# Encoder and gated FFN on eight cores: identity built on GpSimd, loads reordered, the fold and the first keys ahead of tile 1

## The chip, the cores and the metric

The kernel runs on all eight NeuronCores of one Trainium2 chip. Each core works on one sequence of the batch (1024 tokens of 128 features) with the same program, and no core speaks to another. A core has five engines with queues of their own: TensorE (PE, matmuls into PSUM), VectorE (DVE), ScalarE (ACT), GpSimd (POOL) and SyncE (SP, which issues most transfers here). They wait for each other through semaphores. The metric is the device time of the slowest core in microseconds.

## The reference

x is (8, 1024, 128), one sequence a core. The first half is an encoder of four layers with linear attention, inside a layer norm and a residual; the second half a gated network with ternary weights, likewise.

```python
x = math.sqrt(d) * layernorm(x_in) + sinusoidal_pos_emb(t, d)
for i in range(4):
    h = layernorm(x) * ln1_s[i] + ln1_b[i]
    q, k, v = h @ Wq[i] + bq[i], h @ Wk[i] + bk[i], h @ Wv[i] + bv[i]
    qp, kp = elu(q) + 1, elu(k) + 1              # 16 heads of 8
    attn = (qp @ (kp^T v)) / (qp @ sum(kp))      # per head
    x = x + attn @ Wo[i] + bo[i]
    h = layernorm(x) * ln2_s[i] + ln2_b[i]
    x = x + relu(h @ W1[i] + b1[i]) @ W2[i] + b2[i]
x = x_in + layernorm(layernorm(x) * lnf_s + lnf_b)
h = silu((n @ w1.T) * s1) * ((n @ w2.T) * s2)    # n = layernorm(x)
h = gelu((h @ h1) * t1); h = gelu((h @ h2) * t2)
x = x + layernorm((h @ w3.T) * s3)
```

## The kernel before, in words

The state is held as features by tokens in `xc` (128 partitions, 1024 columns), in two tiles of 512 tokens, each of two segments of 256. The program is written out by hand: each engine has one list of steps (the blocks at the end of the kernel), and that order is the order of execution; there is no scheduler. A step is a small function that waits for its semaphores and issues its instructions.

**The head.** For each segment VectorE takes statistics of the tokens (`dve_stats0`, L224, and `dve_aggregate0`, L231), ScalarE makes the scale out of the variance with a logarithm and an exponential (`act_rs0`, L409 and L411), VectorE normalises (`dve_norm0`, L239), TensorE transposes against the identity (`pe_transpose0`, L553), and VectorE adds the position embedding (`dve_embed`, L247) into `xc`. Before that TensorE runs filler matmuls on a tile of ones (`pe_warm_up`, L547).

**A layer norm inside a layer.** ScalarE squares (`act_square`, L431), TensorE sums over the features by a matmul with ones (`pe_var`, L588), ScalarE takes logarithm and exponential (L450, L455), and VectorE multiplies, once rounded to the matmul's format (`dve_hi`, L313, into `hhi`) and once in full (`dve_full`, L323, into `hf`); the difference of the two, `hlo`, comes from GpSimd for most segments (`lo`, L330).

**The fold.** Scale and bias of the layer norm are folded into the weights: `folds` makes a small matrix out of `rowdiff` (an identity with a last row of -1), `pe_fold` multiplies the weights with it (L576; part 0 is q, k, v, part 1 is W1), `dve_fold_add` adds the bias row `br` (L290) after `dve_plus` has added one to its row 127 (L282). ScalarE rounds the result (`act_qkv_hi`, L416, into `whi`) and the remainder goes to `wlo` (for layer 0 by `dve_qkv_lo`, L524; elsewhere by GpSimd, L519). GpSimd centres W2 and Wo (`pool_centre`) from row sums that VectorE takes (`dve_row_sums`, L297).

**Keys and values.** `pe_kv_hi` (L605, L606) and `pe_kv_lo` (L614) fill a bank per segment; ScalarE exponentiates (`act_key`, L461) and copies (`act_value`, L467), VectorE finishes (`dve_kp`, L340; `dve_qp`, L346, for the queries), TensorE sums over all tokens (`pe_kvsum`, L647), and VectorE masks that sum by heads into `kbc` and `kvm` (`dve_kv_masks`, L352 and L353). Everything of the attention behind that needs the sum over all tokens.

**Constants.** One array from the host, `consts`, holds identity, head mask, `rowdiff` and centring matrix side by side; ScalarE's queue loads it into `cst`. The embedding is loaded whole on SP's queue behind both tiles of x, and the weights of layer 0 (first `wall` transfer: q, k, v and W1, 448 KB; second: W2 and Wo) behind it. GpSimd clears `br`, `hhi` and `hlo` first of all.

Of the kernel before, what the change touches and what calls it, by code (L numbers as in the profile page):

```python
# [73 lines left out]
def encoder_ffn(nc, x, consts, embed, wpack, vecs, brow, fpack, out):  # L74
    with ExitStack() as ctx:
# [10 lines left out]
        ones = sb("ones", [P, P])  # L86
# [14 lines left out]
        ident, mask, rowdiff, centre = (cst[:, c:c + P] for c in (CI, CM, CR, CC))  # L101
# [176 lines left out]
        def dve_plus(l):  # L278

            dve = nc.vector  # L280
            dve.wait_ge(br_in[l], 16)
            dve.tensor_scalar(br[:, l % 2, 0:2 * D], br[:, l % 2, 0:2 * D], ident[:, P - 1:P], None, ALU.add).then_inc(plus_done, 1)  # L282
# [1209 lines left out]
```

## Time and profile before

| | us |
|---|---|
| median of 3 executions | 196.96 (196.91 to 198.23) |
| the profiled execution as a whole | 197.41 |
| its span on the slowest core (core 7) | 195.6 |
| spans of the eight cores | 191.5 to 195.6 |
| TensorE busy | 175.3 (90% of the span) |
| VectorE, ScalarE, GpSimd busy | 143.1, 126.0, 72.8 |

The span runs from a core's first instruction to its last; the whole execution has some more around it. Times in the rows below are in microseconds from the span's start of the core that is named, and a row's second number is how long the instruction, or the group of instructions merged into the row, took. Idle time before a row stands in brackets with what ended it.

### The profile page before, as it was taken

What the parts mean: (1) busy time and instruction counts of PE and PEld (TensorE: products, weight loads), DVE (VectorE), ACT (ScalarE), POOL (GpSimd) and SP (SyncE); (2) the same over time, 40 slices, a digit from 0 to 9 for tenths busy, and PEclk for the clock granted to TensorE, in tenths of its full rate; (3) what the DMA queues carried; (4) which work ended last, traced back from release to release, by engine and by line L of the source; (5) the groups of instructions that cost most, each with busy time, mean ns of one, the idle gap of its engine ahead of it and who ended that gap; (6) DMA issues with size and microseconds to landing.
All of it is one profiled execution on the core that took longest, in us unless ns stands there. A gap on an engine that the chain in (4) does not pass through costs nothing.

```text
span 195.6 us, 3057 instructions; the slowest of 8 cores (191.5 to 195.6 us)
## 1 busy us (share of the span) xinstructions
PE 175.3 (90%) x954; PEld 144.7 (74%) x954; DVE 143.1 (73%) x374; ACT 126.0 (64%) x308; POOL 72.8 (37%) x95
## 2 busy tenths in 40 slices
PE   7259989999999999999999899999399989999970
PEld 7139876988878878878888767899277667888850
DVE  1648887898888898888889877979629655555264
ACT  2234857776796766795887777646236179998561
POOL 8032542735674654575566437000307120000020
PEclk9757999999999999999999999999859999999999
DMA  4999305000004000000000000000000000000012
GB/s 104 275 310 348 150 3 163 1 0 3 0 5 157 5 0 0 0 2 3 0 0 0 5 0 0 0 3 2 3 3 3 0 0 2 0 3 0 0 38 69
DMA packets 2618, 8.13 MB, mean 42 GB/s; under 512 B 420, under 2 KB 932, under 8 KB 2472
## 3 DMA queue, kind: packets, MB, share of 16 engines
q1 hardware_dynamic: 2312, 7.62, 12.3%
q10 hardware_dynamic: 288, 0.28, 0.8%
q8 instruction: 10, 0.16, 0.3%
q14 instruction: 8, 0.07, 0.1%
HBM read 7.38 MB, written 0.52 MB: 40 GB/s over the span
## 4 chain that ended last, share of the span: by engine, by line
PE 60%; DVE 21%; ACT 6%; DMA 5%; issue 4%; POOL 1%; DVEq 0%; SPq 0%; ACTq 0%; POOLq 0%
PE bank L866 8%; PE bank L588 8%; PE bank L869 8%; DMA wall<-wpack 5%; DVE alo L379 5%; PE bank L576 4%; PE bank L673 4%; PE bank L656 3%; PE bank L647 3%; PE bank L695 3%; PE bank L696 2%; PE bank L622 2%; PE bank L620 2%; PE bank L621 2%; PE bank L704 2%
## 5 line engine op out<-in xcount | busy, mean ns | idle before, releaser
L330 POOL TENSOR_TENSOR hlo<-hf,hhi 127x256 fp32r<-127x256 f32 x28 | 20.5, 741 | 18.7 <-DVE hf L323 17.9
L588 PE MATMUL bank<-sq,ones 128*128 128x256 f32 x64 | 20.0, 413 | 1.5 <-DVE fold L276 1.0
L519 POOL TENSOR_TENSOR wlo<-wall,whi 128x512 fp32r<-128x512 f32 (+1 forms) x11 | 13.3, 1208 | 19.5 <-ACT whi L416 19.5
L450 ACT ACTIVATE bank<-bank 128x256 f32<-128x256 f32 x32 | 11.7, 365 | 12.9 <-PE bank L588 12.5
L379 DVE SCALAR_TENSOR_TENSOR alo<-bank,ahi 128x512 fp32r<-128x512 f32 x32 | 19.4, 678 | 0.0
L492 ACT ACTIVATE ahi<-bank 128x512 fp32r<-128x512 f32 x32 | 16.5, 603 | 3.6 <-PE bank L704 3.6
L313 DVE TENSOR_TENSOR hhi<-xc,bank 127x256 fp32r<-127x256 f32 x32 | 13.4, 418 | 7.2 <-ACT bank L455 6.8
L866 PE MATMUL bank<-ahi,fhi 128*128 128x512 f32 x40 | 16.0, 400 | 1.5 <-DVE g L905 0.8
L695 PE MATMUL bank<-hhi,whi 128*128 128x256 f32 x64 | 17.2, 304 | 0.1
L431 ACT ACTIVATE sq<-xc 128x256 f32<-128x256 f32 x27 | 11.0, 415 | 9.7 <-DVE xc L385 6.3
L620 PE MATMUL bank<-ahi,whi 128*128 128x256 f32 (+1 forms) x48 | 16.5, 343 | 0.5 <-DVE alo L379 0.5
L869 PE MATMUL bank<-alo,fhi 128*128 128x512 f32 x40 | 15.6, 391 | 0.0
L696 PE MATMUL bank<-hhi,wlo 128*128 128x256 f32 x64 | 15.6, 280 | 0.0
L622 PE MATMUL bank<-alo,whi 128*128 128x256 f32 (+1 forms) x48 | 15.3, 318 | 0.0
L621 PE MATMUL bank<-ahi,wlo 128*128 128x256 f32 (+1 forms) x48 | 15.3, 318 | 0.0
L588 PEld LDWEIGHTS bank<-sq,ones 128*128 128x128 f32 x64 | 10.7, 197 | 4.9 <-ACT sq L431 3.5
L540 POOL TENSOR_TENSOR flo<-fw,fhi 128x512 fp32r<-128x512 f32 x11 | 13.8, 1278 | 0.0
L955 ACT ACTIVATE g<-bank,vec 128x512 f32<-128x512 f32 x16 | 11.5, 720 | 3.3 <-PE bank L869 3.2
L695 PEld LDWEIGHTS bank<-hhi,whi 128*128 128x128 f32 x64 | 12.0, 188 | 1.5 <-DVE hf L323 0.8
L866 PE MATMUL bank<-ghi,fhi 128*128 128x512 f32 x32 | 12.6, 395 | 0.0
L869 PE MATMUL bank<-glo,fhi 128*128 128x512 f32 x32 | 12.6, 392 | 0.0
L455 ACT ACTIVATE bank<-bank 128x256 f32<-128x256 f32 x32 | 11.9, 373 | 0.6
(154 smaller groups left out, 492.2 us busy)
## 6 DMA issues: line engine op xcount, KB each, us to landing
fw<-fpack SPq DMA_DIRECT2D x1, 2816.0 KB, 19.1
wall<-wpack SPq DMA_DIRECT2D x4, 448.0 KB, 7.1
wall<-wpack SPq DMA_DIRECT2D x4, 320.0 KB, 7.5
xt<-x SPq DMA_DIRECT2D x2, 256.0 KB, 4.7
emb<-embed SPq DMA_DIRECT2D x1, 512.0 KB, 7.8
out<-ob SPq DMA_DIRECT2D x4, 128.0 KB, 1.9
cst<-consts ACTq DMA_DIRECT2D x1, 256.0 KB, 6.6
br<-brow SPq DMA_DIRECT2D x4, 3.5 KB
```

Of the source, the lines that this page charges most:

```text
L330: engine.tensor_tensor(feats(hlo)[:, seg(s)], product, feats(hhi)[:, seg(s)], ALU.subtract).then_inc(lo_done[s], 1)
L379: dve.scalar_tensor_tensor(alo[:, m, tile(t)], bank(4 * t + m), 0.0, ahi[:, m, tile(t)], ALU.max, ALU.subtract).then_inc(rlo_done, 1)
L492: act.activation(ahi[:, m, tile(t)], bank(4 * t + m), ACT.Relu).then_inc(rhi_done, 1)
L540: pool.tensor_tensor(flo[:, w], fw[:, w], fhi[:, w], ALU.subtract).then_inc(flo_done, 1)
L588: pe.matmul(rstd(j, s), ones[:, :], sq[:, seg(s)], start=True, stop=True).then_inc(var_done, 1)
L620: pe.matmul(out_ap, lhi, rhi, start=start, stop=False)
L621: pe.matmul(out_ap, llo, rhi, start=False, stop=False)
L622: return pe.matmul(out_ap, lhi, rlo, start=False, stop=stop)
L695: pe.matmul(o, whi[:, l % 2, w1_cols(m)], hhi[:, seg(s)], start=s % SPT == 0, stop=False)
L696: pe.matmul(o, wlo[:, l % 2, w1_cols(m)], hhi[:, seg(s)], start=False, stop=False)
L866: pe.matmul(out_ap, fhi[:, w], xh, start=start, stop=False)
L869: return pe.matmul(out_ap, fhi[:, w], xl, start=False, stop=stop)
```

## The change

The host's constants shrink to head mask and centring matrix. The identity (`eye`) and `rowdiff` (`diff`) are made on GpSimd by two selects from the tile of ones. The three clears (`br` in two halves, `hhi`, `hlo`) move from GpSimd to VectorE, ahead of its first statistics. On SP's queue the order is now tile 0 of x, weights of q, k, v of layer 0, bias row, half the embedding, tile 1 of x, the other half, W1, W2 and Wo, constants, and then the weights of layer 1. ScalarE makes the folds of layer 0, GpSimd adds the one to `br` and makes `wlo` of layer 0's q, k, v. TensorE folds ahead of the transposes, with 13 more fillers between its first steps, and has the keys of segment 0 ahead of the variance of segment 2; the fold of W1 and its add, the row sums and the small constants come later.

```diff
+        def pool_eye():
+            pool = nc.gpsimd
+            pool.wait_ge(ones_set, 1)
+            pool.affine_select(ident, ones[:, :], [[-1, P]], ALU.is_equal, 0.0, base=0, channel_multiplier=1).then_inc(eye_set, 1)
+            pool.wait_ge(eye_set, 1)
+            pool.affine_select(rowdiff, ident, [[0, P]], ALU.not_equal, -1.0, base=1 - P, channel_multiplier=1).then_inc(eye_set, 1)
+        def act_folds0():
+            act = nc.scalar
+            act.wait_ge(eye_set, 2)
+            act.wait_ge(vec_in, 16)
+            for fold, s, b in ((fold1, VS1, VB1), (fold2, VS2, VB2)):
+                act.activation(fold[:, 0, 0:P - 1], rowdiff[:, 0:P - 1], ACT.Identity, scale=vec[:, s:s + 1])
+                act.activation(fold[:, 0, P - 1:P], vec[:, b:b + 1], ACT.Copy).then_inc(fold_in, 1)
...
-                for t in range(TILES):
-                    sp.dma_start(xt[...], x[...]).then_inc(x_in[t], 16)
-                sp.dma_start(emb[:, :], embed).then_inc(emb_in, 16)
+                load_x(0)
+                sp.dma_start(wall[:, 0, 0:OW1], wpack[:, 0:OW1]).then_inc(wq_in, 16)
                 sp.wait_ge(br_set, 1)
                 load_bias(0)
+                load_embed(0)
+                load_x(1)
+                load_embed(1)
                 load_weights(0)
+                sp.dma_start(cst[:, :], consts).then_inc(cst_in, 16)
+                load_weights(1)
+                sp.wait_ge(br_set, 2)
                 load_bias(1)
-                load_weights(1)
...
-                pool.memset(br[:, :, :], 0.0).then_inc(br_set, 1)
+                pool_eye()
                 pool.memset(v[:, :, D:D + 2], 1.0).then_inc(v_set, 1)
-                pool.memset(hhi[:, :].bitcast(F32), 1.0).then_inc(set_done, 1)
-                pool.memset(hlo[:, :].bitcast(F32), 0.0).then_inc(set_done, 1)
...
                 pool_final_shift()
-                pool.wait_ge(cst_in, 16)
+                plus(pool, 0)
+                pool_qkv_lo(0)
                 folds(pool, 1)
...
-                act.dma_start(cst[:, :], consts).then_inc(cst_in, 16)
...
                 pe_warm_up(WARM_UP, HEAD_WARM)
-                pe.wait_ge(cst_in, 16)
+                pe.wait_ge(eye_set, 1)
+                pe_fold(0, 0)
+                pe_warm_up(3, HEAD_WARM)
                 pe_transpose0(0)
                 pe_transpose0(1)
+                pe_warm_up(4, HEAD_WARM)
                 pe_var(0, 0)
-                pe_fold(0, 0)
                 pe_var(0, 1)
+                pe_warm_up(6, HEAD_WARM)
                 pe_transpose0(2)
                 pe_transpose0(3)
-                pe_constants()
-                pe_fold(0, 1)
                 for l in range(L):
+                    if l == 0:
+                        pe_kv_hi(0, 0)
                     pe_var(2 * l, 2)
```

VectorE at the start of the program, before:

```order
L224 BN_STATS st<-xt 128x6 x4
L231 BN_AGGR mv<-st 128x2 x4
L224 BN_STATS st<-xt 128x6 x2
L239 TENSOR_SCALAR qp<-xt,mv,rs 128x128 x4
L224 BN_STATS st<-xt 128x6 x2
L231 BN_AGGR mv<-st 128x2 x4
L247 TENSOR_TENSOR xc<-bank,emb 128x256
```

and now:

```order
L1255 MEMSET br 128x896
L1256 MEMSET hhi 128x1024
L1257 MEMSET hlo 128x1024
L1258 MEMSET br 128x896
L222 BN_STATS st<-xt 128x6 x4
L229 BN_AGGR mv<-st 128x2 x4
L237 TENSOR_SCALAR qp<-xt,mv,rs 128x128 x4
L297 TENSOR_TENSOR wall<-bank,br 128x384
L244 TENSOR_TENSOR xc<-bank,emb 128x256 x2
L222 BN_STATS st<-xt 128x6 x4
L229 BN_AGGR mv<-st 128x2 x4
L237 TENSOR_SCALAR qp<-xt,mv,rs 128x128 x4
```

Four clears stand first; tile 0 is normalised, the fold added and tile 0 embedded before the first statistics of tile 1 (the normalised tokens lie in `qp`).

ScalarE after its table load, before:

```order
L409 ACTIVATE rs<-mv 128x2 [waits ag0]
L411 ACTIVATE rs<-rs 128x2 [waits ln0]
L431 ACTIVATE sq<-xc 128x256 [waits x_ready0]
L431 ACTIVATE sq<-xc 128x256 [waits x_ready1]
L450 ACTIVATE bank<-bank 128x256 [waits var_done,set_done]
L455 ACTIVATE bank<-bank 128x256 [waits ln_done]
L416 ACTIVATE whi<-wall 128x384 [waits fold_done]
```

(four such pairs of L409 and L411 stand ahead of the squares) and now:

```order
L428 ACTIVATE fold<-diff,vec 128x127 [waits vec_in,eye_set]
L429 ACTIVATE fold<-vec 128x1
L428 ACTIVATE fold<-diff,vec 128x127
L429 ACTIVATE fold<-vec 128x1
L418 ACTIVATE rs<-mv 128x2 [waits ag0]
L420 ACTIVATE rs<-rs 128x2 [waits ln0]
L418 ACTIVATE rs<-mv 128x2 [waits ag0]
L420 ACTIVATE rs<-rs 128x2 [waits ln0]
L434 ACTIVATE whi<-wall 128x384 [waits fold_done]
L449 ACTIVATE sq<-xc 128x256 [waits x_ready0]
L449 ACTIVATE sq<-xc 128x256 [waits x_ready1]
L468 ACTIVATE bank<-bank 128x256 [waits var_done]
```

The folds, with their wait for GpSimd's `diff`, stand ahead of the scales, and the rounding of the weights ahead of the squares.

VectorE from the last segment's `hhi` of layer 0 to `kbc`, before:

```order
L313 TENSOR_TENSOR hhi<-xc,bank 127x256
L320 TENSOR_TENSOR bank<-xc,bank 127x256
L330 TENSOR_TENSOR hlo<-bank,hhi 127x256
L340 SCALAR_TENSOR_TENSOR kp<-kp,bank 128x256 x2
L346 SCALAR_TENSOR_TENSOR qp<-qp,bank 128x512
L282 TENSOR_SCALAR br<-br,cst 128x256
L340 SCALAR_TENSOR_TENSOR kp<-kp,bank 128x256 x2
L346 SCALAR_TENSOR_TENSOR qp<-qp,bank 128x512
L352 TENSOR_TENSOR kbc<-cst,bank 128x128
```

and now:

```order
L320 TENSOR_TENSOR hhi<-xc,bank 127x256
L327 TENSOR_TENSOR bank<-xc,bank 127x256
L337 TENSOR_TENSOR hlo<-bank,hhi 127x256
L297 TENSOR_TENSOR wall<-bank,br 128x512
L347 SCALAR_TENSOR_TENSOR kp<-kp,bank 128x256 x2
L353 SCALAR_TENSOR_TENSOR qp<-qp,bank 128x512
L289 TENSOR_SCALAR br<-br,eye 128x256
L304 TENSOR_REDUCE rsum<-wall 128x5
L347 SCALAR_TENSOR_TENSOR kp<-kp,bank 128x256 x2
L353 SCALAR_TENSOR_TENSOR qp<-qp,bank 128x512
L361 TENSOR_TENSOR kbc<-cst,bank 128x128
```

The add of W1's fold (L297) and the row sums (L304) stand in this stretch now; before, they stood ahead of it, between the segments.

## Rows read from the trace of the kernel before

**Rows 1.** Spans of two cores and their mean granted clock.

```profile
core 2: 193.7 us, clock 0.964
core 7: 195.6 us, clock 0.955
```

**Rows 2.** Timeline of core 7, the head: start, us, engine, line, output and inputs.

```profile
0.98 4.09 PE L547 MATMUL bank<-ones 128*128 128x128 f32 x22 [0.98 <-POOL ones L1073]
...
4.19 0.88 DVE L224 BATCH_NORM_STATS2 st<-xt 128x6 f32<-128x128 f32 x4 [4.19 <-DMA xt<-x]
...
5.48 0.20 ACT L411 ACTIVATE rs<-rs 128x2 f32<-128x2 f32 x1
...
7.18 0.49 DVE L224 BATCH_NORM_STATS2 st<-xt 128x6 f32<-128x128 f32 x2 [1.84 <-DMA xt<-x]
7.59 1.10 DVE L239 TENSOR_SCALAR qp<-xt,mv,rs 128x128 f32<-128x128 f32 x4
...
8.32 1.11 PE L553 MATMUL bank<-cst,qp 128*128 128x128 f32 x4 [3.24 <-DVE qp L239]
```

**Rows 3.** Timeline of core 7, from the weights' landing to segment 2.

```profile
13.39 1.65 PE L576 MATMUL bank<-wall,fold 128*128 128x192 f32 x4 [1.78 <-DMA wall<-wpack]
...
15.08 0.56 DVE L290 TENSOR_TENSOR wall<-bank,br 128x384 f32<-128x384 f32 x1 [2.92 <-PE bank L576]
...
15.67 0.52 ACT L416 ACTIVATE whi<-wall 128x384 fp32r<-128x384 f32 x1 [3.19 <-DVE wall L290]
...
20.01 0.42 DVE L313 TENSOR_TENSOR hhi<-xc,bank 127x256 fp32r<-127x256 f32 x1 [0.48 <-ACT bank L455]
```

**Rows 4.** Chain of waits of core 7: start, us, what.

```profile
2.83 10.51 DMA wall<-wpack
...
20.14 0.45 PE bank L588 x2
20.61 0.37 ACT bank L450
```

**Rows 5.** Timeline of core 7, from segment 3 to `kbc`.

```profile
21.58 0.42 DVE L313 TENSOR_TENSOR hhi<-xc,bank 127x256 fp32r<-127x256 f32 x1
...
24.02 1.27 POOL L519 TENSOR_TENSOR wlo<-wall,whi 128x512 fp32r<-128x512 f32 x1 [0.82 <-ACT whi L416]
24.04 1.40 DVE L282 TENSOR_SCALAR br<-br,cst 128x256 f32<-128x256 f32 x1
...
27.02 0.29 DVE L352 TENSOR_TENSOR kbc<-cst,bank 128x128 f32<-128x128 f32 x1 [0.33 <-PE bank L647]
```

**Rows 6.** Timeline of core 2, its first statistics and its `kbc`.

```profile
6.37 0.87 DVE L224 BATCH_NORM_STATS2 st<-xt 128x6 f32<-128x128 f32 x4 [6.37 <-DMA xt<-x]
...
25.24 0.29 DVE L352 TENSOR_TENSOR kbc<-cst,bank 128x128 f32<-128x128 f32 x1 [0.33 <-PE bank L647]
```

**Rows 7.** Stretches of core 7: busy us by engine, granted clock, DMA share, GB/s.

```profile
6.00:7.00 1.00, 0.00 (x0) 0.00 (x0) 0.00 (x0) 0.01 (x1) 0.00 (x0) 1.00 0.93 334
7.00:8.00 1.00, 0.00 (x0) 0.00 (x0) 0.82 (x4) 0.00 (x0) 0.00 (x0) 0.65 1.04 338
12.00:13.00 1.00, 0.00 (x0) 0.00 (x0) 0.16 (x1) 0.45 (x2) 0.21 (x2) 0.50 0.96 320
```

**Rows 8.** Groups of core 7 by shape: busy us, mean ns, idle before.

```profile
L346 DVE SCALAR_TENSOR_TENSOR qp<-qp,bank 128x512 f32<-128x512 f32 x2 | 1.4, 677 | 0.0
...
L275 DVE TENSOR_SCALAR fold<-cst,vec 128x127 f32<-128x127 f32 x2 | 0.5, 275 | 0.0
...
L254 POOL TENSOR_SCALAR kbc<-ones,vec 128x128 f32<-128x128 f32 x1 | 0.6, 619 | 0.1
```

**Rows 9.** DMA issues of core 7: count, KB each, us from issue to landing.

```profile
emb<-embed SPq DMA_DIRECT2D x1, 512.0 KB, 7.8
cst<-consts ACTq DMA_DIRECT2D x1, 256.0 KB, 6.6
```

**Rows 10.** Core 7: line L282 (ns min/median/max), and normalising of tile 1.

```profile
L282 DVE TENSOR_SCALAR br<-br,cst x4: 338/340/1401, 10.3 to 67.5; 128x256 f32<-128x256 f32 x4
...
10.91 1.25 DVE L239 TENSOR_SCALAR qp<-xt,mv,rs 128x128 f32<-128x128 f32 x4
```

More of the change, by code:

```diff
@@ L85, in encoder_ffn @@
         cst = sb("cst", [P, CCOLS])
-        ones = sb("ones", [P, P])
+        ones, eye, diff = sb("ones", [P, P]), sb("eye", [P, P]), sb("diff", [P, P])
         vec = sb("vec", [P, VCOLS])
@@ L100, in encoder_ffn @@
         lomax = sb("lomax", [P, FSLOTS])
-        ident, mask, rowdiff, centre = (cst[:, c:c + P] for c in (CI, CM, CR, CC))
+        ident, rowdiff = eye[:, :], diff[:, :]
+        mask, centre = cst[:, CM:CM + P], cst[:, CC:CC + P]
         lay = ExitStack()
@@ L135, in encoder_ffn @@
         wa_in, wb_in, br_in = ([sem(f"{n}{l}") for l in range(L)] for n in ("wa_in", "wb_in", "br_in"))
-        cst_in, vec_in, emb_in, fw_in = sems("cst_in vec_in emb_in fw_in")
+        cst_in, eye_set, vec_in, wq_in, fw_in = sems("cst_in eye_set vec_in wq_in fw_in")
+        emb_in = [sem(f"emb_in{t}") for t in range(TILES)]
         set_done, br_set, v_set, ones_set, f_const = sems("set_done br_set v_set ones_set f_const")
@@ L276, in folds, with plus @@
                 engine.tensor_copy(fold[:, l % 2, P - 1:P], vec[:, b + l:b + l + 1]).then_inc(fold_in, 1)
[L278 to L282, printed above, removed]
+        def plus(engine, l):
+            engine.wait_ge(br_in[l], 16)
+            engine.wait_ge(eye_set, 1)
+            engine.tensor_scalar(br[:, l % 2, 0:2 * D], br[:, l % 2, 0:2 * D], ident[:, P - 1:P], None, ALU.add).then_inc(plus_done, 1)
         def dve_fold_add(l, n):
@@ L540, in pool_f_lo, with pe_warm_up @@
                 pool.tensor_tensor(flo[:, w], fw[:, w], fhi[:, w], ALU.subtract).then_inc(flo_done, 1)
-        def pe_warm_up(n):
+        def pe_warm_up(n, k=WARM):
             for _ in range(n):
-                nc.tensor.matmul(bank(WARM)[:, 0:P], ones[:, :], ones[:, :], start=True, stop=True)
+                nc.tensor.matmul(bank(k)[:, 0:P], ones[:, :], ones[:, :], start=True, stop=True)
         def pe_transpose0(s):
@@ L566, in pe_fold @@
             half = (w.stop - w.start) // 2
-            pe.wait_ge(wa_in[l], 16)
+            pe.wait_ge(wq_in if l == 0 and n == 0 else wa_in[l], 16)
             pe.wait_ge(fold_in, 2 * l + n + 1)
@@ L1115, in _ @@
                 act.dma_start(vec[:, :], vecs).then_inc(vec_in, 16)
-                act.dma_start(cst[:, :], consts).then_inc(cst_in, 16)
                 act.preload_act_table_set("natural_log_exp_and_others")
-                for s in range(SEGS):
-                    act_rs0(s)
+                act_folds0()
+                act_rs0(0)
+                act_rs0(1)
+                act_qkv_hi(0)
                 act_square(0, 0)
                 act_square(0, 1)
-                act.wait_ge(set_done, 2)
                 act_ln_var(0, 0)
@@ L1148, in _ @@
                     act_q(l, 1)
+                    if l == 0:
+                        act_constants()
                     act_w2_hi(l)
@@ L1228, in _ @@
             def _(dve):
+                dve.memset(br[:, 0, :], 0.0).then_inc(br_set, 1)
+                dve.memset(hhi[:, :].bitcast(F32), 1.0).then_inc(set_done, 1)
+                dve.memset(hlo[:, :].bitcast(F32), 0.0).then_inc(set_done, 1)
+                dve.memset(br[:, 1, :], 0.0).then_inc(br_set, 1)
                 dve_stats0(0)
@@ L1283, in _ @@
                     if l == 0:
-                        dve_plus(1)
+                        plus(dve, 1)
+                        dve_row_sums(0)
                     dve_kp(l, 2)
@@ L1308, in _ @@
                         folds(dve, l + 2)
-                        dve_plus(l + 2)
+                        plus(dve, l + 2)
                     dve_low_max(new[1:] if l == L - 1 else new[1:2])
```

86 lines of the change are left out of this document (45 added, 41 removed).

## Prediction, made before the changed kernel ran

> **What bounds the kernel now.** I read the spans of the cores first, then the timeline of the slowest one, and compared where the cores part. The slowest core takes 195.6 us, core 2 takes 193.7 [rows 1]; the execution as a whole took 197.41, so 1.81 us lie outside the span, and it stands 0.45 above the median of 196.96. A landmark splits the kernel: VectorE's first write of `kbc`, when the keys and values of layer 0 have been summed. It starts at 27.02 on core 7 [rows 5] and at 25.24 on core 2 [rows 6]. What follows takes 195.6 - 27.02 = 168.6 and 193.7 - 25.24 = 168.5 us: nothing that the change touches lies there. So the question is only how early `kbc` can start.
>
> Ahead of it the chain of waits begins with the transfer of the first weights, 10.51 us from its issue at 2.83 [rows 4]; TensorE folds at 13.39 when they land, VectorE adds at 15.08, ScalarE rounds at 15.67 [rows 3]. Meanwhile the first tile of x is there at 4.19, its scale is ready at 5.48 + 0.20 = 5.68, yet VectorE normalises only at 7.59, since statistics of tile 1 are queued ahead and wait for their transfer until 7.18; the transposes follow at 8.32 [rows 2]. TensorE had nothing after its filler matmuls (0.98 to 5.07 [rows 2]); its granted clock fell in the slice 7 to 8 (1.00, then 0.65, and 0.50 at 12 [rows 7]; full speed is 2.4 GHz and half is 1.2), and everything up to the first keys ran at half speed.
>
> **The change, part by part,** on core 7's clock.
>
> Memsets. VectorE now clears `br`, `hhi` and `hlo`: 896 + 1024 + 1024 + 896 = 3840 elements ahead of its first statistics. The trace has no VectorE memset. Bounds: 512 columns take 677 ns [rows 8] and 256 take 420 [rows 3], so 1.0 ns a column at the slow rate; where both sides lie in SBUF and one tensor is read, 256 take 338 [rows 10] and 127 take 275 [rows 8], so 0.49 at the fast rate. That is 3.9 or 1.9 us, and 0.3 for four starts. I take the slow end, since nothing says that a memset belongs to the fast forms. From 0.8, VectorE is free at 5.0 (or 3.0). x lands at 4.19, so this costs 0.8 us, or nothing. The Trainium skill (VectorE: DVE Perf Modes, Zero memsets can be issued as uint32) says that a memset takes one cycle per element whatever the type; at its 0.96 GHz that would be 4.0 us by that page, while at the fast rate the sum would be 0.8 shorter.
>
> Identity on GpSimd. `eye` and `diff` are two new selects of 128x128 from 1.0 on. Their nearest row is 0.62 us for 128x128 on GpSimd [rows 8]; a longer custom instruction is possible. With 0.6 to 1.3 each, `diff` is there by 3.6 at the latest. ScalarE then makes the folds: two of 127 columns, between 0.20 for 2 columns [rows 2] and 0.52 for 384 [rows 3], so 0.3 each, with two single columns 0.9 in all. They stand **ahead** of the first scales in ScalarE's order, which are due at 5.0 + 1.05 = 6.05. Free if `diff` and `vec` are there by 5.1.
>
> First transfers. `wall` for q, k, v (192 KB) is second in SP's queue. What stood there, tile 1 of x (256 KB), landed by 7.18 [rows 2] although `cst` moved beside it and landed 6.6 after its issue, at 7.8 [rows 9]. So 4.5 to 7.2; I take 5.6, by the share of bytes. The fold (1.65 cold [rows 3], half of that at full clock) is done by 6.5, at worst 8.1, and is due at 7.6 below. The first half of the embedding completes 0.73 MB, and 0.8 MB had landed at 7.8: due 8.15. Tile 1 completes 0.99 MB; between 0.8 at 7.8 and 1.3 at 9.44 (issue at 1.64, 7.8 to landing [rows 9]) that is 8.4: due 9.0. All hidden, with 0.3 to 0.6 us to spare. `cst` is used only near `kbc`.
>
> Chain of tile 0. Statistics begin at 5.0, normalising 5.68 - 4.19 = 1.5 later, 6.5, and its four take 1.10 [rows 2]: 7.6. Fold add 0.56 [rows 3]: 8.15. Two embedding adds of 0.42: 9.0. ScalarE: rounding 8.2 to 8.7 (0.52 [rows 3]), two squares to 9.5; variance 0.45 and logarithm 0.37 [rows 4] end at 10.0, the exponential at 10.4. Then the scales of tile 1 follow, 0.2 an operation: the first pair ends at 10.9. VectorE waits for it, normalises tile 1 until 12.0, makes `hhi` and `hf` of segment 0, and embeds segment 2 at 12.7. GpSimd's rounding remainder is ready before 10 and releases the first keys at 12.4.
>
> Segments 2 and 3. From that embedding: add 0.42, variance 0.45, logarithm 0.37, square and exponential of the same 256 columns on ScalarE 0.4 each, and five handovers of 0.04: `hhi` of segment 2 at 15.0. Before it was 20.01 [rows 3]. Segment 3 comes 21.58 - 20.01 = 1.57 later [rows 3, 5]: 16.5.
>
> Last stretch. Before, `kbc` comes 27.02 - 21.58 = 5.44 after that [rows 5]. VectorE sets this stretch, and two steps now stand in it that used to lie in gaps: the add of the second fold (512 columns, 0.68 as in [rows 8]) and the row sums (640 columns at 1.0 ns and a start, 0.8). On the other side, `br` plus one took 1.40 at 24.04, having begun 0.02 behind a GpSimd remainder of 1.27 [rows 5]; its other executions take 0.34 [rows 10]. That remainder now waits for the centring, and that for the row sums, which come after this operation, so it can't be beside it: -1.06. Net 0.68 + 0.81 - 1.06 = +0.43 or, rounded, 0.4. The constants' two matmuls move to a gap of TensorE's, their copies to ScalarE, which was idle there. `kbc`: 16.5 + 5.44 + 0.43 = 22.4 (rounded).
>
> Sum: core 7 gains 27.02 - 22.4 = 4.6, and ends at 22.4 + 168.6 = 191.0. But the time is that of the slowest core. Core 2 got x only at 6.37 [rows 6]; no reordering helps that, and all follows 1.37 later: 23.8 + 168.5 = 192.3. With 1.81 outside and 0.45 off to stand beside the median: **193.6 us** with such a late core, 192.4 without. I take the first: one of eight cores in the one execution shown had it, and three executions agreed within 0.7%.
>
> **Rivals.**
> A. **TensorE's clock still falls.** For it: on a late core TensorE idles from 5.1 to 7.4, and before, the clock fell during an idle stretch of 3.3 us (5.07 to 8.32 [rows 2]). At half speed four passes took 1.11 us [rows 2], so the six fillers (twelve passes) ahead of tile 1's transposes take some 3 us and end at 13.1, where the transposes are due at 11.5: +1.6, **195.2**. Against: on a punctual core the fold, the transposes and 13 new fillers leave no idle stretch above 0.6. 20%.
> B. **Memsets at the fast rate and no late core.** `kbc` at 21.6: **191.6**. 10%.
> C. **GpSimd's new work blocks normalising.** `br` plus one moved to GpSimd, about 1.2 us for 256 columns, and waits for its row of `br` behind the weights. If it starts at 6.4, VectorE's normalising stands behind it as `br` did at 24.04 [rows 5]: up to +1.1, **194.7**. Against: normalising beside GpSimd's folds took 1.25 instead of 1.10 [rows 2, 10], 0.15 more only. The Trainium skill (SBUF — State Buffer, Who interferes with whom) states that whoever issues first gets the shared port pair for the whole instruction and the other fully blocks. By that rule, it is 1.1; by the row of 1.25, 0.15. 10%, and late transfers, which cost about as much, are in it.
> D. **The selects are slow, and it ends slower.** ScalarE's scales wait behind the folds, these behind `diff`. On the late core nothing is lost up to 5.1 + 1.4 = 6.5; the gain of 3.4 is gone at `diff` = 9.9, that is with 4.4 us a select, and the kernel is over 1% slower from 11.9. With 5.5 each: 12.0, so 5.5 later, **199.1**. Against: 0.62 for a plain GpSimd operation of this size. 5%.
> E. **Nothing gained**: another core-wide limit, such as a later GpSimd chain (centring, then two remainders of 1.27) reaching into the attention: **196.5**. GpSimd is free at about 25.5, and its squares are wanted 4.5 after `kbc`, at 27. 5%.
>
> **Numbers.** The forecast has 50%, A to E as given. A difference of 1% (below 195.0, above 198.9) is what a measurement can tell here. Faster: nearly all of the forecast, B, and half of A and C: 0.73; slower: D, 0.05; the rest 0.22. The range must hold 80%: from 191.8, which takes in no late core and a part of B, to 196.3, which takes in A, C and a late transfer on top.
>
> **What would show it.** VectorE's first statistics at 5.0 on punctual cores, not at 4.2; `diff` before 4; normalising at 6.5; first keys at 12.4; `hhi` of segments 2 and 3 at 15.0 and 16.5; `br` plus one at 0.34 in layer 0; `kbc` at 22.4, and 168.5 behind it unchanged; granted clock 1.00 from 5 on. A select above 2 us, a granted clock of 0.5 between 8 and 14, or a stretch behind `kbc` longer than 169 would make the forecast wrong.

## The result

The changed kernel takes **194.0 us** (median of 6 runs, 193.7 to 195.4), the kernel before, run beside it, 197.1 (196.9 to 198.2): a ratio of 0.9845, 95% interval 0.9813 to 0.9876, so 1.2 to 1.9% faster. A second series of the same kernel gave 193.85 us and 0.9821 (0.9781 to 0.9861). The forecast was 193.6, its range 191.8 to 196.3. The execution that was profiled is the slowest of its six, 195.4 us with a span of 193.7.

Spans of two cores in the profile after, the slowest and the fastest (they answer to [rows 1]):

```profile
core 4: 193.7 us, clock 0.991
...
core 5: 189.8 us, clock 0.989
```

The mean granted clock is 0.981 to 0.991 over the eight cores, where it was 0.955 to 0.981. Timeline of core 5, a punctual core (its x is there before VectorE is done with the clears), from the span's start to `kbc` (start, us, engine, line, operation, output and inputs; the bracket is idle time before and what ended it). It answers to [rows 2, 3, 5]:

```profile
1.05 0.81 DVE L1255 MEMSET br<- 128x896 f32 x1 [1.05 <-PEq L1517]
2.02 0.91 DVE L1256 MEMSET hhi<- 128x1024 f32 x1 [0.16 <-issue]
...
4.86 0.81 DVE L222 BATCH_NORM_STATS2 st<-xt 128x6 f32<-128x128 f32 x4
...
6.33 1.11 DVE L237 TENSOR_SCALAR qp<-xt,mv,rs 128x128 f32<-128x128 f32 x4 [0.38 <-ACT rs L420]
7.36 0.55 DVE L297 TENSOR_TENSOR wall<-bank,br 128x384 f32<-128x384 f32 x1
...
10.71 1.12 DVE L237 TENSOR_SCALAR qp<-xt,mv,rs 128x128 f32<-128x128 f32 x4 [1.08 <-ACT rs L420]
...
15.06 0.42 DVE L320 TENSOR_TENSOR hhi<-xc,bank 127x256 fp32r<-127x256 f32 x1 [1.25 <-ACT bank L473]
...
16.52 0.42 DVE L320 TENSOR_TENSOR hhi<-xc,bank 127x256 fp32r<-127x256 f32 x1 [0.70 <-ACT bank L473]
...
19.58 0.35 DVE L289 TENSOR_SCALAR br<-br,eye 128x256 f32<-128x256 f32 x1
19.84 0.82 DVE L304 TENSOR_REDUCE rsum<-wall 128x5 f32<-128x640 f32 x1
...
22.23 0.29 DVE L361 TENSOR_TENSOR kbc<-cst,bank 128x128 f32<-128x128 f32 x1 [0.33 <-PE bank L657]
```

The same core on GpSimd, ScalarE and TensorE:

```profile
1.51 0.29 POOL L267 TENSOR_SCALAR_AFFINE_SELECT diff<-eye 128x128 f32<-128x128 f32 x1
...
4.25 0.40 ACT L428 ACTIVATE fold<-diff,vec 128x127 f32<-128x127 f32 x1 [1.73 <-DMA vec<-vecs]
...
5.59 0.89 PE L589 MATMUL bank<-wall,fold 128*128 128x192 f32 x4
...
6.99 0.95 PE L565 MATMUL bank<-eye,qp 128*128 128x128 f32 x4
```

The reader is to see three things. The wait for the weights, with which the chain of before began [rows 4], is gone: the fold's matmuls start at 5.59 (13.39 before [rows 3]) and take 0.89 us instead of 1.65. Tile 0 is normalised at 6.33, not 7.59 [rows 2]. And `kbc` starts at 22.23, where core 7 had 27.02 and core 2 had 25.24 [rows 5, 6] (23.8 to 27.0 over the eight cores before). Five of the eight cores look like this (22.2 to 22.4), and a sixth, core 3, whose fold starts only at 7.09, has 23.3. The other two got x and the vectors late; this is core 4:

```profile
6.53 0.87 DVE L222 BATCH_NORM_STATS2 st<-xt 128x6 f32<-128x128 f32 x4 [1.59 <-DMA xt<-x]
6.78 0.40 ACT L428 ACTIVATE fold<-diff,vec 128x127 f32<-128x127 f32 x1 [4.28 <-DMA vec<-vecs]
...
23.96 0.29 DVE L361 TENSOR_TENSOR kbc<-cst,bank 128x128 f32<-128x128 f32 x1 [0.33 <-PE bank L657]
```

The granted clock over the span in 40 slices (9 is 90% or more), core 7 of the kernel before and then core 4 of the changed one. It now stays at the high level through the head. The other dip, at the start of the gated network at about 140 us, stands in both:

```profile
PEclk9757999999999999999999999999859999999999
```

```profile
PEclk9999999999999999999999999999879999999999
```

### The profile page after: what moved, and what is told of

The parts are those of the page before. It is cut to its first block, busy times and chain, and to the rows that moved or that the text cites. A ratio compares the mean times of both kernels' runs of the same rounds, so it can differ in the third digit from the quotient of the medians.

```text
span 193.7 us, 3123 instructions; the slowest of 8 cores (189.8 to 193.7 us)
## 1 busy us (share of the span) xinstructions
PE 176.4 (91%) x980; PEld 145.7 (75%) x980; DVE 144.5 (75%) x370; ACT 127.0 (66%) x314; POOL 71.9 (37%) x96
## 4 chain that ended last, share of the span: by engine, by line
PE 62%; DVE 21%; ACT 7%; issue 4%; DMA 3%; POOL 0%; DVEq 0%; ACTq 0%
PE bank L878 8%; PE bank L601 8%; PE bank L881 8%; DVE alo L388 5%; PE bank L685 4%; PE bank L589 3%; PE bank L657 3%; PE bank L666 3%; DMA vec<-vecs 3%; PE bank L707 3%; PE bank L708 2%; PE bank L632 2%; PE bank L631 2%; PE bank L630 2%; PE bank L624 2%
## 5 line engine op out<-in xcount | busy, mean ns | idle before, releaser
L537 POOL TENSOR_TENSOR wlo<-wall,whi 128x512 fp32r<-128x512 f32 (+1 forms) x12 | 14.3, 1193 | 19.9 <-ACT whi L434 19.9
L601 PE MATMUL bank<-sq,ones 128*128 128x256 f32 x64 | 19.0, 399 | 1.0 <-ACT sq L449 0.8
L468 ACT ACTIVATE bank<-bank 128x256 f32<-128x256 f32 x32 | 11.7, 365 | 12.2 <-PE bank L601 11.8
L510 ACT ACTIVATE ahi<-bank 128x512 fp32r<-128x512 f32 x32 | 16.5, 604 | 3.6 <-PE bank L716 3.6
L449 ACT ACTIVATE sq<-xc 128x256 f32<-128x256 f32 x27 | 10.9, 414 | 9.9 <-DVE xc L394 6.3
L630 PE MATMUL bank<-ahi,whi 128*128 128x256 f32 (+1 forms) x48 | 16.5, 343 | 0.5 <-DVE alo L388 0.5
L601 PEld LDWEIGHTS bank<-sq,ones 128*128 128x128 f32 x64 | 10.2, 188 | 4.6 <-ACT sq L449 3.2
L559 PE MATMUL bank<-ones 128*128 128x128 f32 x72 | 11.5, 322 | 1.1 <-POOL ones L1098 1.1
```

Of the source, the lines that this page charges most:

```text
L510: act.activation(ahi[:, m, tile(t)], bank(4 * t + m), ACT.Relu).then_inc(rhi_done, 1)
L537: pool.tensor_tensor(wlo[:, l % 2, cols], wall[:, l % 2, cols], whi[:, l % 2, cols], ALU.subtract).then_inc(done, 1)
L601: pe.matmul(rstd(j, s), ones[:, :], sq[:, seg(s)], start=True, stop=True).then_inc(var_done, 1)
L630: pe.matmul(out_ap, lhi, rhi, start=start, stop=False)
```

## The experiments

Every kernel below is an edit of the changed one. "kbc" is the start of VectorE's first write of it in the profiled execution, over the eight cores; the changed kernel has 22.2 to 24.0.

| kernel | us (median) | ratio to before (95%) | kbc |
|---|---|---|---|
| changed | 194.0 | 0.9845 (0.9813 to 0.9876) | 22.2 to 24.0 |
| changed, second series | 193.85 | 0.9821 (0.9781 to 0.9861) | 22.2 to 23.3 |
| clears_pool | 194.5 | 0.9811 (0.9776 to 0.9845) | 21.9 to 23.9 |
| loads_old | 200.3 | 1.0112 (1.0075 to 1.0149) | 27.2 to 30.1 |
| no_fillers | 195.45 | 0.9837 (0.9788 to 0.9885) | 22.7 to 25.1 |
| eye_loaded | 198.6 | 1.0029 (1.0000 to 1.0058) | 24.5 to 29.3 |
| select_late5 | 194.8 | 0.9864 (0.9800 to 0.9929) | 23.4 to 24.7 |
| select_late9 | 199.5 | 1.0110 (1.0044 to 1.0176) | 27.9 to 28.9 |
| late9_warm | 198.3 | 1.0044 (1.0016 to 1.0072) | 26.9 to 27.3 |
| stats_old | 196.6 | 0.9938 (0.9902 to 0.9974) | 24.1 to 25.5 |
| scales_first | 193.4 | 0.9796 (0.9732 to 0.9859) | 21.6 to 23.0 |
| sums_early | 194.0 | 0.9827 (0.9778 to 0.9875) | 22.3 to 23.3 |
| all_better | 193.2 | 0.9789 (0.9751 to 0.9828) | 21.0 to 22.5 |

The kernel before took 197.1, 197.9, 198.1 and 197.6 us in the four series, so only ratios are compared between series.

**Are the clears on VectorE a cost?** clears_pool gives `hhi` and `hlo` back to GpSimd.

```
 pool.memset(v[:, :, D:D + 2], 1.0)
+pool.memset(hhi[:, :].bitcast(F32), 1.0)
+pool.memset(hlo[:, :].bitcast(F32), 0.0)
...
-dve.memset(hhi[:, :].bitcast(F32), 1.0)
-dve.memset(hlo[:, :].bitcast(F32), 0.0)
```

> The changed kernel with the clears of hhi and hlo back on GpSimd (behind the two selects); the two of br stay on VectorE. My theory: a core whose tile of x comes at 4 us is held by the clears (first statistics at 4.86 in the changed kernel), a core whose tile comes at 6.5 isn't, and the late core sets the time. Then first statistics at 4.0 to 4.3 and kbc at 21.5 on punctual cores, 6.5 and 23.9 on late ones, and a time of 193.8 to 194.1. Rival: the clears cost every execution their 0.8 us, since most executions have no late core: 193.2.

Statistics started at 3.75 to 4.19 on four cores instead of 4.86, but `kbc` came at 21.9 to 22.5 there, not at the 21.5 that I had expected: at most 0.4 sooner, as the folded weights became the last to come (on core 3 the fold starts at 5.71, when normalising has begun at 5.39); a core with late x stayed at 23.9. The ratio's interval overlaps the changed kernel's. So the clears cost at most 0.4 us on a punctual core and nothing that the time of eight cores shows.

**Which part carries the gain?** loads_old puts the first transfers into their old order: both tiles of x and the embedding ahead of the bias and the first weights.

```
 load_x(0)
-sp.dma_start(wall[:, 0, 0:OW1], wpack[:, 0:OW1])
-...load_bias(0), load_embed(0)
 load_x(1)
+load_embed(0)
 load_embed(1)
+...load_bias(0)
+sp.dma_start(wall[:, 0, 0:OW1], wpack[:, 0:OW1])
```

> The changed kernel with the first transfers in the old order: both tiles of x, the embedding (in two halves), the bias row, and only then the weights of q, k, v (192 KB, alone as in the change). My theory: the early weights are worth what the fold add then waits for: they complete 1.2 MB instead of 0.47 and land at 9.0 to 9.5 instead of 5 to 7, the fold's add comes at 10.3 instead of 7.4 (9.1 on a late core), and VectorE's queue behind it (embedding, tile 1) goes with it: kbc at 25 on all cores, time 195.2. Rival: the gain comes from the engines' order alone and the loads are hidden: 194.0.

The direction was right, the size 5 us short. Timeline of core 2, then stretches of its TensorE (stretch, length and busy us, granted clock, DMA share, GB/s):

```profile
6.33 1.12 DVE L237 TENSOR_SCALAR qp<-xt,mv,rs 128x128 f32<-128x128 f32 x4 [0.38 <-ACT rs L420]
...
10.83 1.62 PE L589 MATMUL bank<-wall,fold 128*128 128x192 f32 x4 [4.78 <-issue]
...
13.52 1.06 PE L565 MATMUL bank<-eye,qp 128*128 128x128 f32 x4
```

```profile
8.00:10.00 2.00, 0.00 (x0) 0.82 1.03 216
10.00:12.00 2.00, 1.17 (x4) 0.50 0.95 283
```

The normalised tile 0 is there at 6.33 as in the changed kernel, but its transposes stand behind the fold on TensorE, so they start at 13.52, where the changed kernel's core 5 has 6.99. Late first weights now hold up everything, also x, which they did not in the kernel before; and TensorE, idle meanwhile, drops to half its clock. The new order on TensorE is good only with the new order of transfers: this half of the change alone is worse than none. The other half alone, new transfers under the old order of the engines, was not tried.

eye_loaded keeps the new order but takes the identity and `diff` from the constants, loaded on ScalarE's queue, instead of from GpSimd.

```
-ident, rowdiff = eye[:, :], diff[:, :]
+ident, rowdiff = cst[:, CI:CI + P], cst[:, CR:CR + P]
...
-pool_eye()
+act.dma_start(cst[:, :], consts).then_inc(cst_in, 16)
```

> The changed kernel with identity and rowdiff loaded again with the constants (256 KB on ScalarE's queue, as in the kernel before) instead of made on GpSimd. My theory: the constants land at 7.8 us; the folds, and the scales behind them in ScalarE's order, wait for that, so normalising starts at 9.1 on every core instead of 6.3 (8.05 on a late one), and the tile of x, which shares the engines with the constants, comes 0.2 later: kbc at 25.1, time 195.2. Rival: the identity is not what matters, since the late core's tile of x comes at 6.5 anyway and the constants with it: 194.2.

```profile
8.58 0.40 ACT L431 ACTIVATE fold<-cst,vec 128x127 f32<-128x127 f32 x1 [5.65 <-DMA cst<-consts]
```

This row of ScalarE on core 5 shows the wait that GpSimd's selects took away: the constants end at 8.6 (7.4 to 9.7 over the cores), where `diff` was ready at 1.8. The scales of tile 0 are queued behind the folds, and the whole gain is gone (1.0029). I had expected 195.2, about 3 us too little: I had let the constants land at 7.8 on every core, and had priced the wait alone.

**What does a late fold cost, and why more than its delay?** Two kernels keep every transfer and only delay the selects, by GpSimd clears that otherwise come later. This is rival D of the prediction, made true in two sizes.

```
 pool.wait_ge(ones_set, 1)
+pool.memset(hf[:, :], 0.0)
+pool.memset(ahi[:, :, :].bitcast(F32), 0.0)
+pool.memset(alo[:, :, :].bitcast(F32), 0.0)   # select_late9 only
 pool.affine_select(ident, ...)
```

> The changed kernel, with GpSimd's clears of hf and ahi put ahead of the two selects that make the identity, so that the second select ends near 6.2 us instead of 1.8. Theory (ScalarE's folds of diff stand ahead of its scales of tile 0, and a core whose x and vec land late folds at 6.8 anyway): the punctual cores fold from 6.3 instead of 4.2 to 5.5, normalise tile 0 at about 7.6 instead of 6.3 and have kbc ready at 23.4 to 23.6 instead of 22.3, while a core with late x stays at 23.9 to 24.0; time 194.0 to 194.5, no or hardly any change. Rival (only the folded weights are late, the folds don't hold the scales): kbc stays at 22.3 to 22.6 on punctual cores. Rival that any delay of the selects counts in full: kbc on all cores 4 us later, 198.

> As the one before, with GpSimd's clear of alo ahead of the selects too, so that the second ends near 9.7 us. It is the slower case of the prediction in size. Theory: every core waits for it, folds at 9.8, normalises tile 0 at 11.1, has kbc ready at 27.0 (3.1 later than the late core of the changed kernel, 4.7 later than its punctual ones); time 197.0, that is, what the kernel before takes. Rival (the folds don't hold the normalising, TensorE has slack for the folded weights): under 1 us lost, 195.

With `diff` at 6.2 the punctual cores fall back to 23.4, as forecast, about what a late core has. Two of the eight had 24.7. The difference is in TensorE's rows, here of core 5 and then of core 0:

```profile
6.90 0.89 PE L591 MATMUL bank<-wall,fold 128*128 128x192 f32 x4 [1.30 <-ACT fold L431]
...
8.29 0.82 PE L567 MATMUL bank<-eye,qp 128*128 128x128 f32 x4
```

```profile
6.90 1.62 PE L591 MATMUL bank<-wall,fold 128*128 128x192 f32 x4 [0.79 <-ACT fold L431]
8.31 1.49 PE L561 MATMUL bank<-ones 128*128 128x128 f32 x6
9.59 1.02 PE L567 MATMUL bank<-eye,qp 128*128 128x128 f32 x4
```

The fold starts at the same 6.90 on both, but fold and fillers run at half rate on core 0, and its transposes come 1.30 later. Its fillers from 1.05 on had been slow too (22 records in 5.06 us, 4.55 on core 5). That alone does not decide it, as core 4 shows, whose 22 took 5.06 as well:

```profile
6.91 0.89 PE L591 MATMUL bank<-wall,fold 128*128 128x192 f32 x4 [0.80 <-ACT fold L431]
```

What else parts cores 0 and 4 stays open. With `diff` at 9.7 this happens on every core, and `kbc` comes at 28.3 to 28.9 on seven of them (27.9 on core 7), not at 27.0. Core 5, ScalarE, TensorE and then a stretch of it:

```profile
9.71 0.40 ACT L431 ACTIVATE fold<-diff,vec 128x127 f32<-128x127 f32 x1 [7.20 <-POOL diff L270]
...
10.35 1.62 PE L592 MATMUL bank<-wall,fold 128*128 128x192 f32 x4 [5.11 <-ACT fold L432]
...
13.04 1.06 PE L568 MATMUL bank<-eye,qp 128*128 128x128 f32 x4
```

```profile
8.00:9.00 1.00, 0.00 (x0) 0.50 0.87 163
```

late9_warm has the same late selects and 33 fillers at the start instead of 11, so that TensorE computes until the fold.

```
-WARM_UP, KEEP_WARM = 11, 8
+WARM_UP, KEEP_WARM = 33, 8
```

> The kernel with all three clears ahead of the selects (second select done near 9.6 us), but with 33 fillers on TensorE at the start instead of 11, so that it computes until about 10 us. There TensorE stood idle from 5.2 to 10.35, its granted clock fell from 1.00 to 0.50 at 7.8, the four matmuls of the fold took 1.62 us instead of 0.89 and the transposes of tile 0 started 2.09 after the normalising instead of 0.65 to 0.75. Theory (the wait costs its length, and the fallen clock 1.3 to 1.5 us more): with the clock held, kbc is ready at 27.0 on all cores instead of 28.3, time 197.9 to 198.2 instead of 199.5. Rival (the extra is due to tile 1's transfers or to VectorE, not to TensorE's rate): kbc stays at 28.3, time 199.5.

Core 5 of it:

```profile
1.05 9.36 PE L562 MATMUL bank<-ones 128*128 128x128 f32 x66 [1.05 <-POOL ones L1101]
10.35 0.89 PE L592 MATMUL bank<-wall,fold 128*128 128x192 f32 x4
...
11.74 0.82 PE L568 MATMUL bank<-eye,qp 128*128 128x128 f32 x4
```

The fold starts at 10.35 in both kernels; the transposes come 1.30 sooner and `kbc` 1.47 (26.86 for 28.33 on core 5). The ratio is 1.0044 for 1.0110, two intervals that overlap, so the trace shows this and the time only makes it likely. So a late fold costs its delay (26.86 - 22.23 = 4.6 for folds at 9.71 instead of 4.25, of which 0.8 was slack), and, once TensorE has been idle through a wait as long as this one, 1.5 more for the clock. That accounts for a part of what I missed in eye_loaded, where the fold took 1.62 on five of eight cores, and in loads_old, where it did so on all. The rest of eye_loaded's miss is the constants themselves: they ended at 9.7 on core 7, whose `kbc` is the latest (29.3), not at 7.8.

**The fillers.** no_fillers leaves out the 13 fillers between TensorE's fold and the transposes of tile 1.

```
 pe_fold(0, 0)
-pe_warm_up(3, HEAD_WARM)
 ...
-pe_warm_up(4, HEAD_WARM)
 ...
-pe_warm_up(6, HEAD_WARM)
```

> The changed kernel without the 13 fillers between TensorE's first steps (the 11 at the start stay). My theory (A of the prediction, turned round): the fillers keep the granted clock at 1.00; without them it falls to 0.50 between 8 and 11 us and stays there until about 15, transposes, variances and first keys of that stretch take twice as long, kbc comes 1 to 2 us later: 195.5. Rival: fold, transposes and variances are dense enough by themselves, the clock stays, and the time is 194.0, or 193.8 as the fillers no longer hold tile 1's transposes.

Core 5, stretches and one row of TensorE:

```profile
10.00:11.00 1.00, 0.59 (x3) 1.00 1.05 210
11.00:12.00 1.00, 0.01 (x1) 0.80 0.90 271
12.00:13.00 1.00, 1.00 (x5) 0.50 1.00 345
```

```profile
11.99 1.21 PE L565 MATMUL bank<-eye,qp 128*128 128x128 f32 x4 [1.41 <-DVE qp L237]
```

Without them the clock falls at 11 us, later than I had expected (8 to 11). On the cores whose x was there by 4.86 (1, 2 and 7) tile 1 is normalised at 10.71 as in the changed kernel, but segment 2's `hhi` comes 0.5 us later and `kbc` at 22.7, 22.8 and 23.2, so 0.5 to 1.0 later. Core 5, with x 0.5 late, has 24.2. In time it is 195.45 us, but the ratio's interval overlaps that of the changed kernel: shown in the trace, not separated in the time.

**VectorE's and ScalarE's order.** stats_old takes the statistics of segment 2 ahead of normalising tile 0 again.

```
+dve_stats0(2)
 dve_norm0(0)
 ...
-dve_stats0(2)
```

> The changed kernel, but VectorE takes the row statistics of segment 2 (tile 1 of x) ahead of normalising tile 0, as before. Theory (this order is one part of the gain, since tile 1 of x now lands behind the first weights): VectorE waits for tile 1 until about 8.0 on punctual cores, normalises tile 0 near 8.6 instead of 6.3, and kbc is ready at 23.6 to 24.3 instead of 22.3; late cores at about 24.5; time 194.6. Rival (VectorE has 1.1 us to spare in front of normalising tile 1, and tile 1's scales come sooner): kbc moves by under 0.4 us, time 193.8 to 194.1.

```profile
8.57 0.49 DVE L222 BATCH_NORM_STATS2 st<-xt 128x6 f32<-128x128 f32 x2 [2.62 <-DMA xt<-x]
8.97 1.10 DVE L237 TENSOR_SCALAR qp<-xt,mv,rs 128x128 f32<-128x128 f32 x4
```

Core 5 normalises 2.64 us later than in the changed kernel (6.33) and has `kbc` at 24.85, 2.62 later: the path passes through here with nothing to spare. Tile 1 landed at 8.57 there, not at 8.0 as I had assumed, so the loss was larger than expected. In time, 0.9 of the 1.55% that the change gains hang on this swap (0.9938 against 0.9845).

scales_first makes the scales of tile 1 before the first layer norm's scales on ScalarE.

```
+act_rs0(2)
+act_rs0(3)
 act_ln_var(0, 0)
 act_rstd(2 * l, 0)
-act_rs0(2)
-act_rs0(3)
...
-pe_warm_up(6, HEAD_WARM)
+pe_warm_up(2, HEAD_WARM)
```

> The changed kernel, but ScalarE makes the scales of tile 1 (L421 and L423) ahead of the first layer norm's scales of segment 0, and TensorE has 2 fillers instead of 6 there. In the changed kernel VectorE stands idle for 1.08 us ahead of normalising tile 1, for these scales. Theory (that wait is on the path): tile 1 is normalised 0.6 to 1.0 us sooner, the last two key segments too, kbc at 21.5 to 21.7 on punctual cores and 23.2 to 23.3 on late ones; time 193.2. Rival (segment 0's scales come later by as much as is won, as the last segments wait for the earlier ones on VectorE): kbc within 0.3 us of the changed kernel, time 194.

```profile
10.02 1.21 DVE L237 TENSOR_SCALAR qp<-xt,mv,rs 128x128 f32<-128x128 f32 x4 [0.37 <-ACT rs L420]
...
21.63 0.29 DVE L361 TENSOR_TENSOR kbc<-cst,bank 128x128 f32<-128x128 f32 x1 [0.33 <-PE bank L657]
```

VectorE's idle time ahead of normalising tile 1 shrinks from 1.08 to 0.37 us and `kbc` comes 0.60 sooner on core 5, as expected. The time, 193.4 us, is near the expected 193.2, but the ratio's interval overlaps that of the changed kernel.

**The last stretch.** sums_early puts the row sums back into VectorE's gap ahead of segment 2's keys.

```
+dve_row_sums(0)
 dve_hi(2 * l, 2)
 ...
 plus(dve, 1)
-dve_row_sums(0)
```

> The changed kernel, with the row sums of the first weights (L304, 0.82 us) taken back into VectorE's idle 1.25 us ahead of segment 2's keys, where the kernel before has them; the plus for layer 1 stays behind segment 3. Theory (what the change moved behind segment 3 lies on the path in full): kbc 0.7 us earlier, 21.5 on punctual cores and 23.2 on late ones, time 193.2. Rival (the last stretch waits for something else, such as GpSimd's low halves of the weights): under 0.2 us, time 194.

This expectation failed. On core 2, where segment 3's `hhi` starts at 16.51, `kbc` comes at 22.31; in the changed kernel's core 5 it was 16.52 and 22.23. Its VectorE and GpSimd, and under them GpSimd of the changed kernel's core 5:

```profile
19.57 1.16 DVE L289 TENSOR_SCALAR br<-br,eye 128x256 f32<-128x256 f32 x1
...
19.30 1.28 POOL L537 TENSOR_TENSOR wlo<-wall,whi 128x512 fp32r<-128x512 f32 x1 [1.06 <-ACT whi L434]
```

```profile
20.75 0.24 POOL L529 TENSOR_SCALAR rsum<-rsum 128x5 f32<-128x5 f32 x1 [4.06 <-DVE rsum L304]
```

The 0.82 us of the row sums are gone, and `br` plus one takes 1.16 instead of 0.35, 0.81 more. It started 0.27 behind GpSimd's remainder (0.02 in [rows 5]) and ended 0.15 after that had. With the row sums early, GpSimd's centring is early too, and its next remainder (19.30) falls on VectorE's `br` plus one (19.57); with the row sums late, GpSimd has nothing to do before 20.75. The Trainium skill (SBUF — State Buffer, Who interferes with whom) states that the port pair which VectorE and GpSimd share is an exclusive lock; for these two forms the trace agrees, 1.16 beside the remainder and 0.35 alone.

all_better joins scales_first, the early row sums, `br` plus one ahead of segment 3's keys (before GpSimd's remainder) and the two clears on GpSimd. Beside the edits shown above it has:

```
 dve_low_max(old[3:])
+plus(dve, 1)
 ...
 dve_qp(l, 0)
-plus(dve, 1)
```

> Three edits of the changed kernel together: the scales of tile 1 ahead of the layer norm's first scales on ScalarE (by itself it had kbc at 21.6 on punctual cores), the row sums ahead of segment 2's keys and the plus for layer 1 ahead of segment 3's, both on VectorE, and the clears of hhi and hlo on GpSimd. Theory (savings on VectorE's path add up: 0.6, then 0.73 and 0.26, then 0.3 to 0.5): kbc at 20.3 to 20.7 on punctual cores and 21.9 to 22.3 on late ones; time 192.2 to 192.6. Rival (the early plus meets GpSimd's low halves and waits, or the first transfers of a late core and the folded weights leave the last two nothing to give): kbc at 21.0 to 21.6, time 193.0 to 193.4.

```profile
14.78 0.35 DVE L289 TENSOR_SCALAR br<-br,eye 128x256 f32<-128x256 f32 x1
...
19.79 0.42 DVE L347 SCALAR_TENSOR_TENSOR kp<-kp,bank 128x256 f32<-128x256 f32 x1 [0.74 <-ACT v L485]
...
21.05 0.29 DVE L361 TENSOR_TENSOR kbc<-cst,bank 128x128 f32<-128x128 f32 x1 [0.15 <-PE bank L657]
```

Core 3: the lock is avoided (0.35), yet 0.82 + 0.35 = 1.17 us of work taken out of the stretch between `hhi` of segment 3 (15.57) and `kbc` brought 5.71 - 5.48 = 0.23. VectorE now waits 0.74 for the values that ScalarE copies. The time, 193.2 us, is the lowest of all, 0.7 under the changed kernel in the same series and 2.1% under the kernel before, but the two intervals overlap; a gain over the changed kernel is likely and not shown. I had expected 192.2 to 192.6; the rival's 193.0 to 193.4 was right on the last stretch.

The changed kernel, once more in that series:

> The changed kernel once more, beside the others of this job. Both theories: kbc at 22.2 to 22.4 on punctual cores and 23.9 on cores whose first x lands at 6.5, time 193.8 to 194.4. If its cores are all punctual, 193.0 to 193.5.

Seven cores had `kbc` at 22.2 to 22.5 and one, with x at 5.87, at 23.31; 193.85 us.

## Why the prediction was right, and where it was not

Of the steps, on a punctual core (core 5), forecast and measured:

| step | forecast | measured |
|---|---|---|
| VectorE free of clears | 5.0 | 4.86 |
| `diff` ready | 3.6 at the latest | 1.8 |
| first weights' fold starts | 5.6 | 5.59 (5.2 to 7.1 on the six) |
| tile 0 normalised | 6.5 | 6.33 |
| fold add done | 8.15 | 7.91 |
| scales of tile 1 | 10.9 | 10.71 (normalising starts) |
| first keys | 12.4 | 12.21 |
| `hhi` of segments 2, 3 | 15.0, 16.5 | 15.06, 16.52 |
| last stretch | 5.87 | 5.71 |
| `kbc`, punctual and late | 22.4, 23.8 | 22.23, 23.96 |

**The gain comes from where the forecast put it**: the wait for the weights and that for tile 1, and the full clock that follows. loads_old, eye_loaded and stats_old each take away one of its conditions and lose about 2 us of `kbc` or more on every core whose x is in time.

**The clears** ran at 0.81 us for 896 columns and 0.91 for 1024, 0.89 ns a column with 0.16 us idle between two. The slow end that I took was nearly right (3.8 us from 1.05 to 4.86). The Trainium skill (VectorE: DVE Perf Modes, Zero memsets can be issued as uint32) has a memset at one cycle per element, 4.0 us by the estimate in the prediction; the trace agrees closely: from one start to the next are 0.97 us for 896 columns and 1.07 for 1024, and all four end at 4.95, 3.90 behind the first start.

**The selects** were mis-sized: 0.6 to 1.3 us each in the forecast, 0.29 measured. Nothing hung on it, since `vec` lands only at 4.25. But the price of rival D was also wrong. I let the gain be used up at `diff` = 9.9 and made the kernel over 1% slower from 11.9; with `diff` near 9.7 it was already 1.1% slower (1.0110, 1.0044 to 1.0176). The rival left out that the wait idles TensorE. With the clock held the ratio is 1.0044 (1.0016 to 1.0072), near the break-even that I had worked out.

**Rival A**, a clock that falls while a late core waits for x, did not come: the late core 4 had its fold at 0.89 us and full clock. It is a near thing, though. Folds no later than core 4's left two of eight cores at half rate in select_late5, and without the new fillers the clock fell.

**The first transfers** were not all hidden, as the forecast had them. On core 3 the fold started at 7.09, behind the normalising at 6.70, and `kbc` came 1.07 later than on core 5 with the first statistics only 0.30 later.

**Rival C**'s GpSimd `br` plus one runs at 4.86 for 0.93 us on core 5, beside the statistics and well ahead of normalising. On core 4 it runs from 7.40 to 8.33 and normalising starts at 8.06; its four take 1.11 us, against 1.10 in [rows 2]. Nothing was blocked. In loads_old the two fell fully side by side, here on core 4:

```profile
6.32 1.33 DVE L237 TENSOR_SCALAR qp<-xt,mv,rs 128x128 f32<-128x128 f32 x4 [0.37 <-ACT rs L420]
6.33 0.93 POOL L289 TENSOR_SCALAR br<-br,eye 128x256 f32<-128x256 f32 x1 [1.26 <-DMA br<-brow]
```

Normalising takes 0.22 more than the 1.11 of core 5 above, not the 1.1 of the rival: of its two prices the row's 0.15 was the nearer.

**The last stretch** came out near the sum (+0.27 against a forecast of +0.43), with each of its terms as in the rows: 0.68, 0.82 and `br` plus one at 0.35. What the prediction did not say is that two of the three are one term: the row sums cost 0.82 and thereby save 0.81, so moving them is free, and taking them out gains nothing.

**The late core** is where the number had some luck. The profiled execution, the slowest of its six, had two such cores and took 195.4. In the second series' profiled execution, 193.75, no core had x later than 5.87. Without a late core the forecast was 192.4. What took its place there was a core with x 1.0 late (23.31, and 168.7 behind it) and a longer part behind `kbc` on a punctual one (22.37 and 169.4). Whether the other executions near the median had late cores isn't known. That `vec` is late too on such a core (6.78) was not foreseen; it cost little, since normalising starts 1.53 behind the statistics there and 1.47 on core 5. Most of 23.96 against 23.8 is x itself, at 6.53 instead of 6.37 [rows 6].

**The part behind `kbc`** is the step that failed, if a small one. I took it for a constant 168.5, read off two of eight cores, and named a stretch longer than 169 as a sign that the forecast is wrong; four of the eight cores show that sign (169.2 to 169.7). It was 167.6 to 169.7 over the cores of this profile, and 167.2 to 170.0 over those of the experiments, and the spread arises near the end. Last stage of the embedding's result, `u`, cores 4 and 5 (ns min/median/max, first and last start):

```profile
L826 DVE SCALAR_TENSOR_TENSOR u<-bank,rf,bfin x8: 319/330/352, 127.4 to 134.6; 128x128 f32<-128x128 f32 x8
```

```profile
L826 DVE SCALAR_TENSOR_TENSOR u<-bank,rf,bfin x8: 322/330/350, 125.7 to 132.9; 128x128 f32<-128x128 f32 x8
```

From `kbc` to the last `u` both take 110.6 to 110.7 us, but behind it core 4 takes 193.7 - 134.6 = 59.1 and core 5 56.9. There TensorE stands idle ahead of the network's first matmul, on core 4 for 3.57 us, and the clock dips (0.76 on core 4 from 140 to 145, 0.78 and 0.88 on core 5 from 135 to 145):

```profile
138.77 0.66 PE L878 MATMUL bank<-hhi,fhi 128*128 128x512 f32 x1 [3.57 <-issue]
```

Core 5 had a like idle time, 3.10, and the clock cost both about the same, 8 and 7 matmuls at 0.63 us instead of 0.39. So neither makes the difference of 2.2: from that first matmul to the end core 4 takes 193.7 - 138.77 = 54.9 and core 5 189.8 - 136.66 = 53.1. Nearly half of that 1.8 has opened when the next group of matmuls starts (145.17 on core 4, 142.23 on core 5, so 6.40 and 5.57 behind the first one): core 4's TensorE waits 0.87 there for GpSimd's `alo`, core 5's does not. A late core that has a long tail gives 23.96 + 169.7 = 193.7 and the 195.4 of the profiled execution; with 168.5 it would have been 192.5. What sets off that wait, and where the rest comes from, stays open; the kernel before has the spread too (167.7 to 168.9).

## What to carry to other kernels

An engine works its queue in order, so a step moved ahead of others passes on all of its own lateness: the kernel with the fold ahead of the transposes is 1.5% faster than the old one with its first weights second in the queue, and 1.1% slower with them last. Price a wait that idles TensorE at its length plus what the matmuls behind it cost at half clock, here 1.5 us for a fold, three fillers and a tile's transposes. And before taking an operation out of a stretch, look at what it keeps the neighbour engine from doing at the same time.

## What the runs showed of the hardware

- A GpSimd select of 128x128 takes 0.29 us, less than half of the 0.62 of a plain GpSimd operation of that size [rows 8].
- Cores whose x lands at 6.5 instead of before 4.9 get their small vectors late as well, though those go by ScalarE's queue (6.78 for 4.25). Which cores it hits changes from execution to execution.
- On core 0 of select_late5 the fold took 1.62 us, the time it takes at half clock, in a stretch (6 to 8 us) for which the trace lists a granted clock of 1.00; its 22 fillers before took 421 ns each by the median (275 at the full rate) and are listed at 1.00 too. In the head of a kernel the duration of a matmul whose other executions are known says more than that column.
